# Other load order in the first stage, the right half of each normalised tile made by GpSimd, and V's evictions by ScalarE

## The edit

Tile 0 is loaded in four pieces with a semaphore each, and its statistics follow the pieces. Tile 1 is loaded ahead of the V weights; the K weights are asked for after tile 3 and the Q weights after tile 4 (before: after tiles 5 and 6); the small constants and the bias of V go from after tile 3 to after tile 5. GpSimd makes the right half from the mean and the reciprocal deviation with one `tensor_scalar`, so its one-column operation and ScalarE's activation go. ScalarE evicts V, one transposed tile later. VectorE makes the left half of a tile right after its statistics for tiles 0 to 4 (before: tiles 0 and 1). The order of TensorE's list is changed.

```diff
--- before.py
+++ after.py
@@ -201,7 +201,6 @@
     st6 = [nc.alloc_sbuf_tensor(f"st6_{i}", [128, 24], F32) for i in range(3)]
     mv2 = [nc.alloc_sbuf_tensor(f"mv2_{i}", [128, 2], F32) for i in range(3)]
     rstd = [nc.alloc_sbuf_tensor(f"rstd_{i}", [128, 1], F32) for i in range(3)]
-    nmr = [nc.alloc_sbuf_tensor(f"nmr_{i}", [128, 1], F32) for i in range(3)]
     warm = nc.alloc_sbuf_tensor("warm", [128, 2], F32)
     corr = nc.alloc_sbuf_tensor("corr", [128, 6], F32)
     red = nc.alloc_sbuf_tensor("red", [128, 2], F32)
@@ -221,8 +220,9 @@
 
     sem = nc.alloc_semaphore
     s_const, s_eye, s_x = sem("const"), sem("eye"), [sem(f"x{i}") for i in range(4)]
+    s_x0 = [sem(f"x0_{i}") for i in range(4)]
     s_small, s_warm = sem("small"), sem("warm")
-    a_apc, a_nmr = sem("a_apc"), sem("a_nmr")
+    a_apc = sem("a_apc")
     s_wst, a_cast = [sem(f"wst{i}") for i in range(4)], sem("a_cast")
     s_wk, s_wq, s_wv, s_bv = sem("wk"), sem("wq"), sem("wv"), [sem("bv0"), sem("bv1")]
     s_one = sem("ones")
@@ -258,9 +258,9 @@
         return 16 * h + j + 1
 
 
-    order_a = [("T", 0), ("V", 0), ("T", 1), ("V", 1), ("T", 2), ("T", 3), ("V", 2), ("T", 4), ("V", 3), ("K", 0),
-               ("T", 5), ("V", 4), ("V", 5), ("T", 6), ("Q", 0), ("T", 7), ("V", 6), ("V", 7), ("T", 8), ("K", 1),
-               ("T", 9), ("V", 8), ("T", 10), ("V", 9), ("Q", 1), ("T", 11), ("V", 10), ("T", 12), ("V", 11), ("K", 2),
+    order_a = [("T", 0), ("T", 1), ("V", 0), ("T", 2), ("V", 1), ("T", 3), ("V", 2), ("K", 0), ("T", 4), ("V", 3),
+               ("T", 5), ("V", 4), ("Q", 0), ("T", 6), ("V", 5), ("T", 7), ("V", 6), ("K", 1), ("T", 8), ("V", 7),
+               ("Q", 1), ("T", 9), ("V", 8), ("T", 10), ("V", 9), ("T", 11), ("V", 10), ("K", 2), ("T", 12), ("V", 11),
                ("T", 13), ("V", 12), ("T", 14), ("Q", 2), ("T", 15), ("V", 13), ("V", 14), ("K", 3), ("V", 15), ("Q", 3),
                ("NK", 0), ("W", 0), ("NQ", 0), ("W", 1)]
     stage_a = [key for key in order_a if key[0] != "T"]
@@ -552,10 +552,6 @@
             e.drain()
             return e.bn_aggr(mv2[par][:], st6[par][:])
 
-        def v_evac(t, bank):
-            e.wait_ge(v_mm, t + 1)
-            e.tensor_copy(V2[0][:, t, :, 0:128], bank[:, 0:256].rearrange("p (h e) -> p h e", h=2)).then_inc(v_ev, 1)
-
         def combine_t(t, which, part=None):
 
             cols = slice(t * 512, (t + 1) * 512)
@@ -724,8 +720,15 @@
         def stats_a(t):
             if t >= 3:
                 e.wait_ge(a_rstd, t - 2)
-                e.wait_ge(a_nmr, t - 2)
-            e.wait_ge(s_x[t % 4], 16 * (t // 4 + 1))
+                e.wait_ge(a_apc, t - 2)
+            if t == 0:
+                for g in range(4):
+                    e.wait_ge(s_x0[g], 16)
+                    e.bn_stats(st6[0][:, 6 * g:6 * g + 6], xa[0][:, 512 * g:512 * (g + 1)])
+                e.drain()
+                e.bn_aggr(mv2[0][:], st6[0][:]).then_inc(a_aggr, 1)
+                return
+            e.wait_ge(s_x[t % 4], 16 * ((t + 3) // 4))
             stats(xa[t % 4], t % 3).then_inc(a_aggr, 1)
 
         def apply_a(t):
@@ -736,22 +739,18 @@
             e.tensor_scalar(ln1bf[t % 4][:, 0:1024], xa[t % 4][:, 0:1024], mv2[t % 3][:, 0:1], rstd[t % 3][:, 0:1],
                             ALU.subtract, ALU.mult).then_inc(a_app, 1)
 
-        stats_a(0)
-        apply_a(0)
-        stats_a(1)
-        apply_a(1)
-        for t in range(2, NT + 1):
+        for t in range(5):
+            stats_a(t)
+            apply_a(t)
+        for t in range(5, NT + 1):
             if t < NT:
                 stats_a(t)
-            if t >= 3:
+            if t >= 6:
                 apply_a(t - 1)
-                v_evac(t - 3, bank_a[("V", t - 3)])
         combine_t(0, 0)
         combine_t(0, 1)
-        v_evac(14, bank_a[("V", 14)])
         weights_q(1, 0)
         square(0, 0)
-        v_evac(15, bank_a[("V", 15)])
         combine_t(0, 2)
         weights_q(1, 1)
         norm_max(0, 0, bank_a[("NK", 0)])
@@ -889,6 +888,10 @@
                 e.activation(qT[h % 2][:, i * 512:(i + 1) * 512], bank[:], AF.Identity,
                              bias=bqk[:, h:h + 1], scale=1.0).then_inc(q_ev, 1)
 
+        def v_evac(t, bank):
+            e.wait_ge(v_mm, t + 1)
+            e.copy(V2[0][:, t, :, 0:128], bank[:, 0:256].rearrange("p (h e) -> p h e", h=2)).then_inc(v_ev, 1)
+
         def product_evac(i, bank):
 
             g, m = divmod(i, 7)
@@ -940,15 +943,8 @@
             e.wait_ge(a_aggr, t + 1)
             if t >= 3:
                 e.wait_ge(a_app, t - 2)
-                e.wait_ge(a_nmr, t - 2)
+                e.wait_ge(a_apc, t - 2)
             rstd_of(t % 3).then_inc(a_rstd, 1)
-
-        def apply_right(t):
-            e.wait_ge(a_nmr, t + 1)
-            if t >= 4:
-                e.wait_ge(a_tr, 2 * (t - 4) + 2)
-            e.activation(ln1bf[t % 4][:, 1024:2048], xa[t % 4][:, 1024:2048], AF.Identity, bias=nmr[t % 3][:, 0:1],
-                         scale=rstd[t % 3][:, 0:1]).then_inc(a_apc, 1)
 
         e.wait_ge(s_warm, 1)
         e.activation(warm[:, 1:2], warm[:, 0:1], AF.Ln, bias=0.0, scale=1.0)
@@ -956,17 +952,24 @@
         ready, late = 0, []
         for kind, u in order_a:
             if kind == "T":
-                while ready < min(NT, u + (1 if u < 2 else 2)):
+                while ready < min(NT, u + (1 if u < 5 else 2)):
                     rstd_a(ready)
-                    apply_right(ready)
                     ready += 1
                 for half in range(2):
                     e.wait_ge(a_tr, 2 * u + half + 1)
                     e.copy(lnT[:, half * 8:half * 8 + 8, u * 128:(u + 1) * 128],
                            ta[2 * (u % 2) + half][:, 0:1024].rearrange("p (c q) -> p c q", c=8)).then_inc(a_ev, 1)
                 for key in late:
-                    kq_evac(0, *key, bank_a[key])
+                    if key[0] == "V":
+                        v_evac(key[1], bank_a[key])
+                    else:
+                        kq_evac(0, *key, bank_a[key])
                 late = []
+            if kind == "V":
+                if u < 13:
+                    late.append((kind, u))
+                else:
+                    v_evac(u, bank_a[(kind, u)])
             if kind == "K" or kind == "Q":
                 if (kind, u) == ("K", 0):
                     e.wait_ge(s_const, 16 * 4)
@@ -1037,24 +1040,24 @@
             c = (p if p < 4 else p % 2) * 1024
             e.tensor_copy(dst[:, c:c + 1024], wst[p // 2 % 2][:, p % 2 * 1024:p % 2 * 1024 + 1024]).then_inc(a_cast, 1)
 
-        def shift(t):
+        def apply_right(t):
             e.wait_ge(a_rstd, t + 1)
-            if t >= 3:
-                e.wait_ge(a_apc, t - 2)
-            e.tensor_scalar(nmr[t % 3][:], mv2[t % 3][:, 0:1], rstd[t % 3][:, 0:1], -1.0,
-                            ALU.mult, ALU.mult).then_inc(a_nmr, 1)
+            if t >= 4:
+                e.wait_ge(a_tr, 2 * (t - 4) + 2)
+            e.tensor_scalar(ln1bf[t % 4][:, 1024:2048], xa[t % 4][:, 1024:2048], mv2[t % 3][:, 0:1],
+                            rstd[t % 3][:, 0:1], ALU.subtract, ALU.mult).then_inc(a_apc, 1)
 
         for t in range(NT):
             if t >= 14:
-                e.wait_ge(s_x[t % 4], 16 * (t // 4 + 1))
+                e.wait_ge(s_x[t % 4], 16 * ((t + 3) // 4))
             if t == 14:
                 e.wait_ge(a_cast, 8)
                 e.dma_start(wb[0][:, 0:2048], wq_h.ap()[1]).then_inc(s_wq, 16)
                 e.dma_start(wb[0][:, 2048:4096], wk_h.ap()[1]).then_inc(s_wk, 16)
             if t == 15:
                 e.dma_start(wb[1][:, 0:4096], wv_h.ap()[1]).then_inc(s_wv, 16)
-            shift(t)
-            for p in {0: range(4), 4: (4, 5), 5: (6, 7)}.get(t, ()):
+            apply_right(t)
+            for p in {1: range(4), 3: (4, 5), 4: (6, 7)}.get(t, ()):
                 cast(p)
         e.wait_ge(s_const, 16 * 4)
         for h in range(H):
@@ -1124,7 +1127,8 @@
             e.dma_start(al_h.ap()[i * 512:(i + 1) * 512].rearrange("(a n) -> a n", a=1),
                         alst[0:1, :]).then_inc(s_al, 16)
 
-        e.dma_start(xa[0], x_h.ap()[0:128, :]).then_inc(s_x[0], 16)
+        for g in range(4):
+            e.dma_start(xa[0][:, 512 * g:512 * (g + 1)], x_h.ap()[0:128, 512 * g:512 * (g + 1)]).then_inc(s_x0[g], 16)
         e.dma_start(small[:], small_h.ap()).then_inc(s_small, 16)
         e.dma_start(eye[:], eye_h.ap()).then_inc(s_eye, 16)
         def load_weight(p):
@@ -1133,21 +1137,22 @@
                 e.wait_ge(a_cast, 2 * (p - 1))
             e.dma_start(wst[p % 2], src).then_inc(s_wst[p], 16)
 
-        load_weight(0)
-        load_weight(1)
         for t in range(1, NT):
             if t >= 4:
                 e.wait_ge(a_app, t - 3)
                 e.wait_ge(a_apc, t - 3)
             e.dma_start(xa[t % 4], x_h.ap()[t * 128:(t + 1) * 128, :]).then_inc(s_x[t % 4], 16)
+            if t == 1:
+                load_weight(0)
```

(9 more changed lines are left out.)

## The program it belongs to

```python
def _layernorm(x, axis=-1, eps=1e-5):
    m = jnp.mean(x, axis=axis, keepdims=True)
    v = jnp.var(x, axis=axis, keepdims=True)
    return (x - m) / jnp.sqrt(v + eps)

# _L0_attn_ref(x, ...)
q = jnp.einsum('bpd,hde->bphe', x, W_Q) + b_Q
k = jnp.einsum('bpd,hde->bphe', x, W_K) + b_K
v = jnp.einsum('bpd,hde->bphe', x, W_V) + b_V
scores = jnp.einsum('bqhe,bkhe->bhqk', q, k) / ATTN_SCALE
scores = jnp.where(causal, scores, IGNORE)
attn = jax.nn.softmax(scores, axis=-1)
z = jnp.einsum('bkhe,bhqk->bqhe', v, attn)
out = jnp.einsum('bqhe,hed->bqd', z, W_O) + b_O

# _L0_ffn_ref(x, ...): weight binarised to its sign times a mean magnitude
return jnp.einsum('bsi,oi->bso', x, bw) + bias

x = x + _layernorm(_L0_attn_ref(_layernorm(x), ...))
x = x + _layernorm(_L0_ffn_ref(_layernorm(x), ...))
```

## Baseline

| what | us |
|---|---|
| median of 3 timed runs (1392.5 to 1393.74) | 1393.69 |
| the profiled execution's own time | 1394.29 |
| its span, slowest core (core 4) | 1392.7 |
| PE busy over the span | 1315.5 (94%) |
| PE busy in stage A, by stretch of 10 us from 10 to 60 us | 4.23, 6.18, 5.70, 9.00, 8.14 |
| start of the statistics of tile 1, tile 6, tile 7 (L551) | 18.48, 42.49, 49.16 |
| first V product (L327) starts | 17.79 |
| last Q product of stage A (L320) ends | 106.08 |
| first exponential (L936) starts | 112.88 |
| mean of one: statistics piece L551, L553, left half L736, V eviction L557 (all DVE) | 0.679, 0.264, 0.862, 0.420 |
| mean of one: right half L950, eviction of half a transposed tile L965 (both ACT) | 1.241, 1.003 |
| one tile's 16 transposes, one V group, one K or Q group on PE in the dense part | 0.89, 1.75, 3.40 |

### Its profile

How to read it: one execution, slowest core, us unless ns; L and a number is a source line. 1 busy time by engine, 2 the same in 40 slices (tenths; PEclk the granted TensorE clock), 3 DMA queues, 4 the chain that set the end, 5 groups by cost and what they waited for, 6 DMA issues and landing times.

```text
span 1392.7 us, 31067 instructions; the slowest of 8 cores (1383.0 to 1392.7 us)
## 1 busy us (share of the span) xinstructions
PE 1315.5 (94%) x10297; PEld 784.8 (56%) x10456; DVE 874.2 (63%) x1646; ACT 650.9 (47%) x1101; POOL 176.3 (13%) x348
## 2 busy tenths in 40 slices
PE   3898999999999999999999999949999999999996
PEld 2674766766766756756757757525444444444443
DVE  4778456555655656655655634316777777777787
ACT  4665656656556556556556556723212121222122
POOL 1112212112112212212112112210000000000000
PEclk8999999999999999999999999979999999999999
DMA  8850266456445446414315204369343445334322
GB/s 276 268 135 24 44 107 97 90 100 97 93 87 100 97 79 107 104 46 105 76 49 105 62 13 88 114 208 265 77 135 91 107 126 131 96 102 145 98 60 93
DMA packets 138098, 149.54 MB, mean 107 GB/s; under 512 B 105172, under 2 KB 114520, under 8 KB 129496
## 3 DMA queue, kind: packets, MB, share of 16 engines
q1 hardware_dynamic: 128728, 101.92, 26.9%
q0 software_dynamic: 9216, 45.62, 17.7%
HBM read 133.88 MB, written 37.75 MB: 123 GB/s over the span
## 4 chain that ended last, share of the span: by engine, by line
PE 83%; DMA 5%; DVE 5%; issue 3%; DVEq 2%; ACT 1%; POOL 0%; SPq 0%; ACTq 0%; POOLq 0%
PE fb L394 23%; PE fb L384 12%; PE sc L537 10%; PE zb L464 8%; PE zb L525 7%; PE fb L525 7%; PE sc L444 6%; PE zb L537 3%; DMA r<-x 2%; DMA zs<-ws 1%; PE fb L334 1%; DMA r<-fwt 1%; PE fb L327 1%; PE sc L345 1%; PE sc L525 1%
## 5 line engine op out<-in xcount | busy, mean ns | idle before, releaser
L936 ACT ACTIVATE ws<-sc,mneg 128x512 bf16<-128x512 f32 (+3 forms) x640 | 395.2, 623 | 331.3 <-PE sc L444 307.9
L394 PE MATMUL fb<-r,ws 128*128 128x512 bf16 x1623 | 417.1, 379 | 6.5 <-DVE ws L626 1.9
L394 PEld LDWEIGHTS fb<-r,ws 128*128 128x128 bf16 x1680 | 161.1, 98 | 150.3 <-issue 13.8
L464 PE MATMUL zb<-ws 128*128 128x129 bf16 x2176 | 228.9, 221 | 3.7 <-POOL ws L1070 2.8
L464 PEld LDWEIGHTS zb<-ws 128*128 128x128 bf16 x2176 | 165.4, 98 | 96.4 <-issue 8.1
L384 PE MATMUL fb<-ws,r 128*128 128x128 bf16 x3136 | 207.2, 219 | 5.5 <-issue 3.8
L1070 POOL TENSOR_TENSOR ws<-ws,tri_sb 128x128 bf16<-128x128 bf16 x256 | 125.6, 496 | 618.4 <-ACT ws L936 616.3
L384 PEld LDWEIGHTS fb<-ws,r 128*128 128x128 bf16 x3136 | 190.9, 98 | 20.6
L444 PE MATMUL sc<-ws 128*128 128x512 bf16 (+3 forms) x575 | 198.1, 346 | 2.2 <-ACT ws L936 2.1
L878 ACT ACTIVATE rstd<-mv,small_sb 128x1 f32<-128x1 f32 x64 | 18.9, 295 | 305.8 <-DVE mv L839 114.8
L537 PE MATMUL sc<-r 128*128 128x512 fp8e4 x720 | 160.3, 379 | 0.0
(11 more groups left out here) (112 smaller groups left out, 1210.7 us busy)
## 6 DMA issues: line engine op xcount, KB each, us to landing
r<-x SPq DMA_DIRECT2D x24, 1024.0 KB, 7.5
r<-fwt SPq DMA_DIRECT2D x64, 256.0 KB, 6.0
out<-ws SPq DMA_DIRECT2D x15, 1024.0 KB, 5.0
zs<-ws SPq DMA_DIRECT2D x64, 128.0 KB, 4.1
wob<-wo POOLq DMA_DIRECT2D x16, 512.0 KB, 13.1
r<-wob POOLq DMA_DIRECT2D x4, 2048.0 KB, 18.7
ws<-x SPq DMA_DIRECT2D x8, 1024.0 KB, 7.4
ws<-wq POOLq DMA_DIRECT2D x15, 512.0 KB, 7.5
```

The lines of the kernel that those rows point to most:

```text
L394: ins = e.matmul(bank[:], w[:, a * 1024 + c * 128:a * 1024 + (c + 1) * 128], b[:, c, t * 512:(t + 1) * 512], start=(first and c == 0), sto ...
L464: ins = e.matmul(zb[u % 3][:, (r % 2) * VW:(r % 2) * VW + 129], P[n % NPT][:, r * 128:(r + 1) * 128], V2[(h // 2) % 2][:, j, h % 2, 0:129] ...
L936: e.activation(P[n % NPT][:, c0:512], bank_s[n][:, c0:512], AF.Exp, bias=mneg[h % 2][:, 0:1], scale=C_ATTN).then_inc(t_exp, 1)
```

## On the chip

Run time went up by 1.6%.

The changed kernel takes 1414.99 us (median of 4 runs, 1414.89 to 1415.39) against 1393.47 us for the kernel before: a ratio of 1.0156, with an interval of 1.0139 to 1.0174, or 21.5 us slower. The forecast was 1389.7 us with a range of 1383 to 1395 us. The profiled execution took 1414.89 us; its slowest core, 6, has a span of 1413.4 us, against 1392.7 us before. Ratios are taken from fast executions alone, in which no group of four cores ran at a lower clock than the other, so they can differ a little from the quotient of two medians.

What follows compares the result with a forecast made beforehand. The prediction took the first 110 us as bound first by loads, then by TensorE. From 1393.7 us it subtracted 3 (loads and earlier work) and 1 (evictions, split tile 0), giving 1389.7 us, range 1383 to 1395.

Steps and rivals of the forecast that it cites:

- The step that failed: First 110 us: without V's eviction VectorE takes about 3.7 to 3.9 us a tile, under TensorE's 4.4, so TensorE stays the limit.
- The right half was priced as one cast: GpSimd's right half, taken as one cast of 1.16 us, mostly runs under the statistics.
- The loads and the order: Early first stage: earlier tile 1 and K weights give TensorE earlier work; 2.5 plus 0.6, some 3 us gained.
- 2.5 us: Tile 7 could be transposed near 57 us, against 59.48 in the kernel before.
- 0.6 us: By tile 7's transposes, TensorE would have done 23.6 us of work against about 23 before.
- the 3.5 us of that step: On VectorE, tile 8's statistics (begun at 54.16 us) and tile 7's left half, about 3.5 us, precede tile 7's transposes.
- The point that tile 8 stays behind the same twelve MB: Load queue: no byte goes away, and tile 8 is behind twelve other MB in both the old and new order.
- The evictions that leave VectorE: Fewer evictions before the end of the stage may give 0.5 us.
- The four pieces of tile 0: Start of the loads: the split tile 0 may give up to 0.5 us.
- The strongest way to the other side: GpSimd and VectorE disturb each other: VectorE's tile reaches about 4.7 us, costing 0.3 us on some eleven tiles; near 1397 us.

## Looking back

### Why the prediction was wrong

- The main cause of the 21.5 us is a loop through ScalarE's list. In the changed lists the reciprocal deviation of a tile stands behind the eviction of an earlier tile's transposes and behind V, K and Q evictions; those transposes wait for their own right half, 4.24 us on GpSimd, and for K or Q groups on TensorE. Moving each deviation one place earlier and nothing else brought the ratio from 1.0156 to 1.0061 (13 us), and shortening the right half to a cast of 1.0 us and nothing else brought it to 1.0043 (16 us). The two overlap, as they cut the same loop. The same 4 us instruction costs 0.19% where the lists are the old ones.
- GpSimd's instruction makes the loss larger but is not needed for it. With the right half back on ScalarE, where it stands in the same list, the changed kernel still lost 1.06%, and the loads (0.23%), TensorE's order (0.38%) and the lists of ScalarE and VectorE (0.46%) cost as much when each was put into the old kernel alone. Nor is a late deviation a cost by itself: with these lists alone it came 6.5 us after the aggregation for tiles 11 to 15, and the kernel lost 0.46%.
- The step that failed is the one that took VectorE's work on a tile, being under TensorE's 4.4 us, to mean that TensorE stays the limit. The prediction priced each engine by its work per tile. By that measure it was even right for VectorE, which went from one tile to the next in 4.11 us where nothing held it (3.76 us in the run with the cast): no engine was full but GpSimd in single stretches. What had to be priced is the way from a tile's variance to its transposed halves, and what stands ahead of it in each in-order list. That distance from aggregation to deviation was 0.5 to 2.3 us before and up to 8.4 us after, and could be read off the diff: V's evictions moved into the list in which the deviations stand, and `2` became `5` in its rule.
- The right half was priced as one cast, 1.16 us, that mostly hides under the statistics. It measured 4.24 us, and TensorE waited 19.8 us for right halves. The row used was for another operation on the same engine; nothing in the trace of before showed a two-step `tensor_scalar` of that width on GpSimd, only one of a single column.
- The loads and the order were to bring 3 us: 2.5 us since tile 7 could be transposed near 57 us, when VectorE has done the statistics of tile 8, and 0.6 us since more products would be done by then. With the loads alone changed the old kernel lost 0.23%. The wait was misread: 54.16 us plus the 3.5 us of that step is 57.7 us, and in the kernel before the left half of tile 7 was ready at 58.0 us while TensorE was in a Q group until 59.6 us; with the new loads alone tile 7's transposes came at 60.48 us, behind a Q group again, and in the changed kernel at 69.81 us. The 0.6 us had no ground, as both lists put the same products ahead of tile 7. The point that tile 8 stays behind the same twelve MB held for the loads alone: its aggregation began at 57.41 us with them and 56.70 us without.
- What was left out of the loads is what stands ahead of them. The V weights land and are cast later (first V product at 21.94 us with the loads alone and 28.24 us in the changed kernel, not 17.79 us). In the changed kernel GpSimd makes two right halves of 4.3 us before these casts, and the load queue stood 16.9 us for them: tile 4 was asked for at 26.60 us instead of 13.74 us, the DMA engines were 54% busy from 20 to 30 us instead of 95%, and the aggregation of tile 8 began 5.5 us late. What this stall is worth in the kernel's time was not tried by itself. And the constants, asked for later, stand ahead of a deviation in ScalarE's list (a wait of 2.8 us in the changed kernel, 3.76 us with the right half back on ScalarE).
- The order of TensorE's list was given no price of its own. Alone it costs 0.38%. In that run TensorE waited 29.3 us for VectorE's left halves, against 18.8 us before; its waits for ScalarE's evictions of transposes did not grow (3.4 against 3.6 us). Which place in the order does it was not tried. The evictions that leave VectorE were to give up to 0.5 us; with V's evictions, the deviations' places and the left halves changed alone the old kernel lost 0.46%.
- The four pieces of tile 0 were to bring up to 0.5 us. In the changed kernel their statistics began at 5.96 us (two pieces, one behind the other), 7.84 and 10.64 us, each time as a piece landed, and the aggregation at 11.41 us, against 10.44 us with one load; in the run with the loads alone it began at 10.03 us. So no gain can be read from it.
- The strongest way to the other side was GpSimd and VectorE disturbing each other, with the time near 1397 us. That happens, but is small on VectorE: a left half took 1.16 to 1.25 us in the five places where a right half ended during it, and 0.81 to 0.83 us in the other eleven, though a right half ran beside each of those too. That is a mean of 0.934 us against 0.862 us, about 1 us over 16 tiles; the statistics are not slowed. GpSimd loses more: a right half took 4.2 to 4.3 us where a left half started just ahead of it or ran across its start, and 3.78 us without. The Trainium skill, "Advanced Engine Details and Errata", Mode Summary under VectorE Performance Modes, says that VectorE's second port is shared with GpSimd and that two-port VectorE work and GpSimd block each other; the trace agrees in part, by these longer durations, but eleven left halves beside a right half were not slowed.
- The clock took part. In the three stretches from 40 to 70 us the granted clock was 0.83, 0.68 and 0.81, against 1.00, 0.83 and 1.00 before; from 20 to 40 us it was 1.00, against 0.72 and 0.77 before. Ahead of its low stretches TensorE had been busy 3.8 us of 10 from 20 to 30 us and 5.7 from 30 to 40 us. A V group at 92 us took 3.06 us and a K group at 108 us 5.09 us, where before they took 1.91 and 3.40 us in the dense part; up to the first exponential the same 663 matmul records cost 4.3 us more. That the holes brought the clock down was not tried by itself.

What stays open: the 0.61% that remain with the deviations one place earlier. Loads and order, which alone cost 0.23% and 0.38%, add up to the same, but that these are the remainder was not tried. The traces say where it lies: with the deviations one place earlier the aggregation of tile 8 began 5.0 us later than before (5.5 us in the changed kernel) and that of tile 15 3.6 us later (12.3 us in the changed kernel). So the early part of the stage, where the load queue still stood 15.7 us for the casts of the V weights, stayed nearly as late as it was.

### What to carry to other kernels

Before moving work to an idle engine, follow one tile through all engines and write down, for each link, what stands ahead of it in that engine's in-order list: a short instruction that everybody waits for (here a one-column deviation of 0.5 us) must not stand behind evictions that wait for the other engines. Do the same for the load queue: which instruction frees the buffer that its next load needs, and what stands ahead of that one. Price an instruction on a new engine by a row of that operation on that engine, and not by a cast of the same shape. When several parts are changed together and each seems harmless, try them apart and the whole with each taken out: here the right half alone cost 3 us and taking it out gave 7 to 16 us.

### What the runs showed of the hardware that was not expected

- GpSimd's `tensor_scalar` on 128x1024, fp32 to bf16, takes 3.8 to 4.3 us with two steps and two columns, 3.63 us with two constants, 2.8 to 3.4 us with one step and a column, 2.8 to 3.1 us with one step and a constant; the cast takes 1.03 us. The Trainium skill, "GPSIMD Engine Reference", Engine selection, has one-input elementwise work on GpSimd at roughly line rate. The cast agrees with it, by 1.03 us; the `tensor_scalar` forms do not, by 2.8 to 4.3 us, and the measurement decides.
- VectorE's statistics do not feel GpSimd: four pieces take 2.45 to 2.47 us beside a right half as before. How a left half (0.81 us undisturbed) fares depends on what GpSimd runs. With the two-step form with columns started just behind it the left half kept its 0.81 us and GpSimd's instruction grew from 3.78 to 4.32 us; with a cast, or with the two-step form with constants, started just behind it the left half took 1.60 to 1.63 us and GpSimd's instruction kept its length.
